# Adjacency pieces cut by destination tile with 8 KB rows, attention matmuls by half batches, and g prepared in eight chunks

## Chip, cores and metric

The kernel runs on one core of a Trainium2 chip. The metric is device time in microseconds (us) for one execution. The engines are TensorE (PE; PEld are its weight loads), VectorE (DVE), ScalarE (ACT), GpSimd (POOL) and SyncE (SP, which issues most transfers). Each runs its own instruction stream in order; streams meet through semaphores.

## The reference, cut to what matters

N = 4096 rows of D = 128 features, and an adjacency matrix adj of 4096 x 4096 int32.

```python
h = logmap0(fun7, c) @ W_att                  # from layernorm(x), W_gcn
e = h @ a_att[:F_] + (h @ a_att[F_:]).T       # score of a pair (i, j)
att = softmax(where(adj > 0, e, -9e15), axis=1)
h_prime = att @ h
emb = proj(elu(h_prime), c)
x = x + expmap0(sigmoid(logmap0(emb, c)), c)
...
logits = layernorm(x) @ Wg + bg               # top 2 of 8 experts
x = x + sum_e w_e * (gelu(xf @ W1[e] + b1[e]) @ W2[e] + b2[e])
```

The score is a sum of a part of i and a part of j, so the part of i cancels in the softmax. What is left for a destination row is a sum over its neighbours j of exp(e_j) times a row, divided by the sum of exp(e_j). The kernel therefore builds one matrix g with the exponentials in its first column and the scaled rows in the other 127, and attention is a product of a 0/1 mask with g.

## The kernel before, in words

There are 32 tiles of 128 rows. Attention handles 4 destination tiles at a time (GB), a batch, so there are 8 batches. For a batch the adjacency arrives in eight **pieces** of 1 MB. Piece q holds, for all four destination tiles, the source tiles 4q to 4q+3; a partition's data in it are four runs of 2 KB. Four buffers (`raw`, RAWS) hold pieces, and SP issues a piece when the mask of the piece four before it is done. DVE turns each piece into a **mask** of 0 and 1 (`make_mask`, L938 to L943), one of eight slots. PE multiplies (`attend_piece`, L518 to L529): per mask four source tiles times two parts of g (a high and a low part, whose sum is the full precision) make eight matmuls of 128x512. So a batch has 64 of them, in one PSUM bank of two in turn, and PE waits for each mask separately.

Behind the last matmul of batch b-1 ACT evicts the sums (`evict`, L726, tile oT). PE then turns them into rows with four small matmuls (`rows_of_sums`, L538 to L544), DVE copies them (`take`, L1125 to L1132), replaces rows without neighbours and divides (`divide`). ACT and DVE go on with elu, norms, roots, a sigmoid, the residual (`residual`), a layernorm and, two and three batches later, the choice of experts (`choice1`, `choice2`) and the places of rows in the experts' lists (`places` on PE, L578 and L581; `place` on DVE, L1244 and following).

All order within an engine is written by hand: each engine has a `batch(b)` that weaves steps of batches b, b-1, b-2 and b-3. On DVE it is: mask 0, exp_bound, mask 1, exp_root (a square root shared with ACT), take, divide, masks 2 and 3, residual, elu, masks 4 and 5, choice1, variance, log_bounds, choice2, norm_scale, log_roots, mask 6, log_scale, mask 7, place. On PE: piece 0, rows of sums, turn (L564), pieces 1 and 2, gate (L570), pieces 3 to 5, places, pieces 6 and 7. On ACT a batch begins with the eviction, followed by the two small activations of exp_norm, that DVE's exp_root waits for, then the elu.

Ahead of batch 1 stands the preparation of g. DVE finds the largest and smallest exponent, writes a flag (L1034) that decides between two paths (the wide one is not taken with these inputs), makes masks 6 and 7 of batch 0, forms two products for the scales (L1039, L1040), and after the branch scales all 32 tiles (L1115), copies the first column (L1119), and subtracts (L1124). ACT copies the high parts (L723), in four pieces of eight tiles. PE runs all high parts of batch 0 over the eight masks, then all low parts. Then PE sums x (L549) and DVE copies that sum (L1312) before its batch 1 begins.

Of the kernel before, what the change touches and what calls it, by code (L numbers as in the profile page):

```python
# [43 lines left out]
NP = 8  # L44
PJ = NT // NP
QW = GB * P
PW = PJ * QW
RAWS = 4
PIECES = NB * NP
AHEAD = NP + RAWS  # L50
ZERO_PIECES = NB - 1
# [27 lines left out]
def gnn_moe_kernel(nc, x_rows, xT_in, adjT, wg_in, wgT_in, wa_in, waT_in, a2_in, gate_in, bg_in, w1_in, b1_in, w2_in, b2_in, out):  # L79
    disp = nc.dram_tensor("disp", [E * REGION + SPARE * P, ROW], F32).ap()  # L80

    unit = nc.dram_tensor("unit", [2 * ZERO_PIECES + 1, P, PW], I32).ap()
    planes = nc.dram_tensor("planes", [TOP * N + (E + SPARE) * P, D], F32).ap()
    with ExitStack() as ctx:  # L84
# [45 lines left out]
        unitz = at("unitz", [P, PW], I32, RAW)[:]  # L130
        unitd = at("unitd", [P, PJ, QW], I32, RAW + 8192)
        unitds = unitd[:].rearrange("p a i -> p (a i)")
# [58 lines left out]
        carry = sb("carry", [P, 1])  # L191
# [48 lines left out]
        s_ww = [sem(f"wide_window_in{k}") for k in range(RAWS)]  # L240
        s_gt = sem("g_tiles")
        s_gf = sem("g_full")
        s_gr = sem("g_rest")
        s_gp = [sem(f"g_part{k}") for k in range(PARTS)]
        s_mask = sem("mask_ready")
        s_at = sem("pieces_done")
# [62 lines left out]
        def _(sp):  # L309
            def batch_rows(b, q):  # L310
                return adjT[bass.ds(GB * b, GB), :, PJ * P * q:PJ * P * (q + 1)].rearrange("k p n -> p k n")

            def piece(slot):
                return raw[:, slot, :].rearrange("p (k n) -> p k n", k=GB)
# [9 lines left out]
            for n in range(RAWS):  # L324
                sp.dma_start(piece(n), batch_rows(0, n)).then_inc(s_adj[n], 16)
# [4 lines left out]
            for n in range(RAWS, AHEAD):  # L330
                sp.wait_ge(s_mask, n - RAWS + 1)
                sp.dma_start(piece(n % RAWS), batch_rows(n // NP, n % NP)).then_inc(s_adj[n % RAWS], 16)

            sp.wait_ge(s_flag, 1)
            wide = sp.value_load(flagi[0:1, 0:1], min_val=0, max_val=1)
            with sp.If(wide > 0):

                for k in range(RAWS):
                    sp.wait_ge(s_adj[k], 16 * (AHEAD // RAWS))
                with sp.Fori(0, NT) as t:  # L340
                    src = adjT[bass.ds(t, 1)].rearrange("a p n -> (a p) n")
                    sp.wait_ge(s_wr, t)
                    sp.dma_start(wide_adj, src).then_inc(s_wa, 16)

                sp.wait_ge(s_wu, 1)
                for n in range(2 * ZERO_PIECES + 1):
                    sp.dma_start(unit[n], unitds if n == ZERO_PIECES else unitz).then_inc(s_wuo, 16)
                sp.wait_ge(s_wuo, 16 * (2 * ZERO_PIECES + 1))
                for n in range(NP, AHEAD):
                    at_n = ZERO_PIECES + n // NP - n % NP  # L350
                    sp.dma_start(raw[:, n % RAWS, :], unit[at_n]).then_inc(s_ww[n % RAWS], 16)
                sp.wait_ge(s_wk, 1)

                for n in range(AHEAD, 2 * NP):
                    at_n = ZERO_PIECES + n // NP - n % NP
                    sp.wait_ge(s_mask, n - RAWS + 1)
                    sp.dma_start(raw[:, n % RAWS, :], unit[at_n]).then_inc(s_adj[n % RAWS], 16)
                with sp.Fori(2, NB) as b:
                    for q in range(NP):
                        src = unit[bass.ds(b + (ZERO_PIECES - q), 1)].rearrange("a p n -> (a p) n")  # L360
                        sp.wait_ge(s_mask, NP * b + (q - RAWS + 1))
                        sp.dma_start(raw[:, q % RAWS, :], src).then_inc(s_adj[q % RAWS], 16)
            with sp.Else():
                for n in range(AHEAD, 2 * NP):
                    sp.wait_ge(s_mask, n - RAWS + 1)
                    sp.dma_start(piece(n % RAWS), batch_rows(n // NP, n % NP)).then_inc(s_adj[n % RAWS], 16)
                with sp.Fori(2, NB) as b:
                    for q in range(NP):
                        src = batch_rows(b, q)
                        sp.wait_ge(s_mask, NP * b + (q - RAWS + 1))  # L370
                        sp.dma_start(piece(q % RAWS), src).then_inc(s_adj[q % RAWS], 16)
# [21 lines left out]
            sp.wait_ge(s_at, PIECES)  # L393
# [82 lines left out]
        def _(pe):  # L476
# [41 lines left out]
            def attend_piece(b, q, par, parts=range(PARTS), wait_sums=True):  # L518

                pe.wait_ge(s_mask, NP * b + q + 1)  # L520
                if q == 0 and wait_sums:
                    pe.wait_ge(s_ev, b - 1)
                edges = mask[:, q, :].rearrange("p (k a i) -> p a k i", k=GB, a=PJ)
                for a in range(PJ):
                    for k in parts:
                        m = mmul(ps[par][:], g[:, k, PJ * q + a, :], edges[:, a],  # L526
                                 start=(q == 0 and a == 0 and k == 0), stop=(q == NP - 1 and a == PJ - 1 and k == PARTS - 1))
                if PARTS - 1 in parts:
                    m.then_inc(s_at, 1)  # L529

            def attend_first():
                for k in range(PARTS):
                    for q in range(NP):
                        if q % 2 == 0:
                            pe.wait_ge(s_gp[k], q // 2 + 1)
                        attend_piece(0, q, 0, (k,), False)
# [48 lines left out]
            def batch(b, par, route=True):  # L585
                attend_piece(b, 0, par, wait_sums=not (isinstance(b, int) and b < 2))
# [890 lines left out]
```

## Time and profile before

| what | value |
|---|---|
| time, median of 3 runs | 487.78 us (485.76 to 487.79) |
| the profiled execution's own time | 487.19 us |
| its span (first to last instruction) | 485.4 us |
| mean granted TensorE clock | 0.848 of full speed |
| adjacency pieces | 64 transfers of 1024 KB, 8.5 us from issue to landing at the median |

The span runs from the first to the last recorded instruction; the execution's own time is 1.8 us more. Preparation, attention and experts follow one another within the span: first attention matmul at 61 us, last eviction of attention sums at about 261 us, experts after it. Busy shares over the whole span mix these stages.

### The profile page before, as it was taken

To read this page: it belongs to the slowest core of one execution; us is meant where nothing else is said; L and a number is where in the kernel's file an instruction comes from. 1 tells how busy PE (TensorE), PEld (TensorE's weight loads), DVE (VectorE), ACT (ScalarE), POOL (GpSimd) and SP (SyncE) were. 2 spreads that over 40 slices of the span, in tenths; PEclk is the share of its full clock that TensorE was granted. 3 is DMA by queue.
4 is the path that set the end of the run, shared out by engine and by line. 5 is a ranking of instruction groups with operands and counts; after the bars stand their busy time and mean duration, and the time that the engine had idled before them with its cause. 6 is when DMAs were issued, how large, how long until landed. Compare 5 with 4: busy or idle time off the path is not lost.

```text
span 485.4 us, 9720 instructions
## 1 busy us (share of the span) xinstructions
PE 324.5 (67%) x2149; PEld 284.5 (59%) x2149; DVE 301.5 (62%) x1195; ACT 269.4 (56%) x998; POOL 176.1 (36%) x242
## 2 busy tenths in 40 slices
PE   1720099798787869597957023069999999999800
PEld 0610077566565757475735022069999999999800
DVE  0597830567687778768775445816666676667435
ACT  1250020174777676667657772038787888878700
POOL 5000000000003518170836336706666766667700
PEclk9975589898997989799987555569999999999965
DMA  3999700599999999899985001312222222222179
GB/s 97 331 388 388 294 1 0 177 364 388 385 383 355 331 360 358 317 371 341 380 342 212 22 28 40 93 45 68 67 65 66 76 71 71 65 66 76 46 230 300
DMA packets 65214, 97.78 MB, mean 201 GB/s; under 512 B 5922, under 2 KB 28704, under 8 KB 64928
## 3 DMA queue, kind: packets, MB, share of 16 engines
q1 hardware_dynamic: 60688, 87.94, 53.3%
q0 software_dynamic: 4496, 9.52, 5.4%
q8 instruction: 10, 0.16, 0.1%
q14 instruction: 20, 0.16, 0.1%
HBM read 85.29 MB, written 12.14 MB: 201 GB/s over the span
## 4 chain that ended last, share of the span: by engine, by line
issue 48%; PE 29%; POOL 17%; SPq 2%; DMA 2%; DVE 0%; POOLq 0%
POOL disp L463 16%; PE ps L635 14%; PE ps L644 13%; SPq L409 2%; PE ps L626 2%; DMA yplane<-planes 1%; DMA disp<-xrow,slot 0%; DMA planes<-ys,yid 0%; DMA xs<-disp 0%; POOL still L454 0%; POOLq L84 0%; POOL spare L425 0%; SPq L390 0%; POOL pad L426 0%; DVE x L1438 0%
## 5 line engine op out<-in xcount | busy, mean ns | idle before, releaser
L526 PE MATMUL ps<-mask,g 128*128 128x512 f32 x512 | 141.0, 432 | 54.5 <-DVE mask L943 36.2
L526 PEld LDWEIGHTS ps<-mask,g 128*128 128x128 f32 x512 | 103.8, 209 | 84.3 <-DVE mask L943 44.0
L454 POOL TENSOR_TENSOR still<-nhalf 128x1 f32<-128x1 f32 x80 | 19.6, 245 | 252.2 <-DVE slot L1257 207.6
L463 POOL DMA_INDIRECT disp<-xrow,slot x64 | 77.3, 1208 | 18.3 <-issue 18.3
L943 DVE TENSOR_SCALAR mask<-raw 128x2048 fp32r<-128x2048 int32 x64 | 77.3, 1226 | 9.7 <-DMA raw<-in_adjT 8.3
L866 ACT ACTIVATE hT<-ps,b1c 128x128 f32<-128x128 f32 x288 | 81.9, 375 | 2.0 <-PE ps L635 2.0
L471 POOL DMA_INDIRECT planes<-ys,yid x72 | 73.1, 1015 | 13.8 <-issue 13.3
L635 PE MATMUL ps<-xsT,w1c 128*128 128x128 f32 x576 | 77.7, 279 | 0.0
L644 PE MATMUL ps<-w2c,hT 128*128 128x128 f32 x576 | 75.8, 275 | 0.0
L635 PEld LDWEIGHTS ps<-xsT,w1c 128*128 128x128 f32 x576 | 71.6, 195 | 0.1
L644 PEld LDWEIGHTS ps<-w2c,hT 128*128 128x128 f32 x576 | 69.9, 192 | 0.0
L1395 DVE TENSOR_SCALAR w1c<-w 128x512 f32 x72 | 31.4, 436 | 46.7 <-issue 32.9
L876 ACT ACTIVATE ys<-ya,xs 128x128 f32<-128x128 f32 x72 | 29.5, 410 | 24.5 <-DVE ya L1410 23.7
L1401 DVE TENSOR_SCALAR w2c<-w 128x512 f32 x72 | 32.2, 447 | 7.9 <-PE ps L644 7.2
L626 PE MATMUL ps<-ident,xs 128*128 128x128 f32 x72 | 20.2, 280 | 18.9 <-DMA xs<-disp 18.9
L882 ACT ACTIVATE xsT<-ps 128x128 f32<-128x128 f32 x72 | 21.9, 304 | 19.3 <-PE ps L626 19.3
L685 ACT ACTIVATE bv<-bv 128x4 f32<-128x4 f32 (+1 forms) x40 | 8.1, 203 | 33.0 <-DVE bv L1161 18.5
L740 ACT ACTIVATE ta<-tk,bv 128x128 f32<-128x128 f32 x32 | 10.2, 391 | 26.0 <-DVE bv L1143 26.0
L1410 DVE TENSOR_TENSOR ya<-ps,b2c 128x128 f32<-128x128 f32 x72 | 20.2, 281 | 3.5 <-PE ps L644 3.5
L626 PEld LDWEIGHTS ps<-ident,xs 128*128 128x128 f32 x72 | 10.5, 146 | 19.3 <-issue 18.0
L698 ACT ACTIVATE sqj<-ps 128x127 bf16<-128x127 f32 x32 | 8.3, 291 | 18.9 <-DVE vec L935 18.9
L564 PE MATMUL ps<-ident,xrow 128*128 128x128 f32 x32 | 5.8, 313 | 18.1 <-ACT xrow L780 18.1
(221 smaller groups left out, 455.6 us busy)
## 6 DMA issues: line engine op xcount, KB each, us to landing
raw<-in_adjT SPq DMA_DIRECT2D x64, 1024.0 KB, 8.5
xs<-disp SPq DMA_DIRECT2D x72, 65.0 KB, 1.9
w<-in_w SPq DMA_DIRECT2D x2, 2048.0 KB, 8.6
yplane<-planes SPq DMA_DIRECT2D x16, 256.0 KB, 4.4
x<-in_x_rows SPq DMA_DIRECT2D x4, 512.0 KB, 11.4
xT<-in_xT SPq DMA_DIRECT2D x4, 512.0 KB, 12.2
out<-x SPq DMA_DIRECT2D x8, 256.0 KB, 4.1
planes<-ys,yid POOLq DMA_INDIRECT x72
```

The source lines that it names most:

```text
L463: pool.indirect_dma_start(disp, bass.IndirectOffsetOnAxis(slot[:, par, i:i + 1], axis=0), xrow[:, par, k, c, :], None).then_inc(s_sc[par], 16)
L471: pool.indirect_dma_start(planes, bass.IndirectOffsetOnAxis(yid[:, j:j + 1], axis=0), ys[:, j, :], None).then_inc(s_yo[j], 16)
L526: m = mmul(ps[par][:], g[:, k, PJ * q + a, :], edges[:, a], start=(q == 0 and a == 0 and k == 0), stop=(q == NP - 1 and a == PJ - 1 and k ...
L626: pe.transpose(ps[(4, 7)[j % 2]][:, 0:P], xs[:, j, 0:D], ident[:]).then_inc(s_T, 1)
L635: m = mmul(ps[j % 4][:, k * P:(k + 1) * P], w1c[:, j % 4, k * P:(k + 1) * P], xsT[:, j % 4, :], start=True, stop=True)
L644: m = mmul(ps[5 + j % 2][:, 0:D], hT[:, j % 4, k * P:(k + 1) * P], w2c[:, j % 4, k * P:(k + 1) * P], start=(k == 0), stop=(k == HK - 1))
L866: m = act.activation(hT[:, j % 4, k * P:(k + 1) * P], ps[j % 4][:, k * P:(k + 1) * P], ACT.Gelu, bias=b1c[:, j % 4, k:k + 1])
L876: act.activation(ys[:, j % 4, :], ya[:, j % 2, :], ACT.Copy, scale=xs[:, j, D:D + 1]).then_inc(s_ys, 1)
L882: act.activation(xsT[:, j % 4, :], ps[(4, 7)[j % 2]][:, 0:P], ACT.Copy).then_inc(s_Tc, 1)
L943: TS(mask[:, q, :], raw[:, q % RAWS, :], 0, None, ALU.is_gt).then_inc(s_mask, 1)
L1395: TS(w1c[:, j % 4, :], w1[:, bass.ds(e * H, H)], 1.0, None, ALU.mult)
L1401: TS(w2c[:, j % 4, :], w2[:, bass.ds(e * H, H)], 1.0, None, ALU.mult)
```

## The change

Four things change.

First, the cut of the pieces. Piece n of batch b is now one destination tile k = n % 4 and one half h of the source tiles (16 tiles), so its rows are single runs of 8 KB. Pieces 0 to 3 are the first half for the four destination tiles, pieces 4 to 7 the second half. A matmul of 128x512 takes one source tile for all four destination tiles, so it now needs four masks: PE's `attend` waits for four masks at once, and the matmuls between two such waits are 32 instead of eight.

Second, the order within a batch. On DVE, masks 2 and 3 stand ahead of the take, and mask 4 ahead of elu. On PE the 64 matmuls are cut 8 | rows of sums, turn | 16 | gate | 8, 16 | places | 16.

Third, the preparation. g is scaled and split in eight chunks of four tiles. DVE scales chunks 0, 2, 4, 6, ACT chunks 1, 3, 5, 7; ACT writes each high part, DVE each low part; PE takes a chunk's high and low part in turn. Masks 6 and 7 of batch 0 stand within the split instead of between the flag and the products.

Fourth, four small loads (gate weights and biases) stand on SP's queue behind the first ten pieces instead of behind the first four. The wide path is adapted too; it is not executed.

```diff
-NP = 8
-PJ = NT // NP
+HALF = NT // 2
+PW = HALF * P
+NP = 2 * GB
 QW = GB * P
-PW = PJ * QW
...
-AHEAD = NP + RAWS
+FIRST = 6
+AHEAD = FIRST + RAWS
+GCH = 4
+NGC = NT // GCH
...
-            def batch_rows(b, q):
-                return adjT[bass.ds(GB * b, GB), :, PJ * P * q:PJ * P * (q + 1)].rearrange("k p n -> p k n")
...
+            def piece(n):
+                b, h, k = n // NP, n % NP // GB, n % GB
+                return adjT[GB * b + k, :, PW * h:PW * (h + 1)]
...
+            def attend(b, h, par, first, last, wait_sums=False):
+
+                edges = mask[:, GB * h:GB * (h + 1), :].rearrange("p k (a i) -> p a k i", a=HALF)
+                if first == 0:
+                    pe.wait_ge(s_mask, NP * b + GB * (h + 1))
+                    if wait_sums:
+                        pe.wait_ge(s_ev, b - 1)
+                for a in range(first, last):
+                    for k in range(PARTS):
...
             def attend_first():
...
+                for h in range(2):
+                    edges = mask[:, GB * h:GB * (h + 1), :].rearrange("p k (a i) -> p a k i", a=HALF)
+                    pe.wait_ge(s_mask, GB * (h + 1))
+                    for c in range(HALF // GCH):
+                        for k in range(PARTS):
+                            pe.wait_ge(s_gp[k], HALF // GCH * h + c + 1)
...
             def batch(b, par, route=True):
-                attend_piece(b, 0, par, wait_sums=not (isinstance(b, int) and b < 2))
+                Q = HALF // 4
+                attend(b, 0, par, 0, Q, wait_sums=not (isinstance(b, int) and b < 2))
                 rows_of_sums(b - 1, 1 - par)
                 if route:
                     turn(b - 3, 1 - par)
-                attend_piece(b, 1, par)
-                attend_piece(b, 2, par)
+                attend(b, 0, par, Q, 3 * Q)
                 if route:
                     gate(b - 3)
-                attend_piece(b, 3, par)
-                attend_piece(b, 4, par)
-                attend_piece(b, 5, par)
+                attend(b, 0, par, 3 * Q, HALF)
+                attend(b, 1, par, 0, 2 * Q)
                 if route:
                     places(b - 3)
-                attend_piece(b, 6, par)
-                attend_piece(b, 7, par)
+                attend(b, 1, par, 2 * Q, HALF)
...
+            def split_g(source):
+                for c in range(NGC):
+                    cs = slice(GCH * c, GCH * (c + 1))
+                    if c % 2 == 0:
+                        if c + 1 < NGC:
+                            for t in range(GCH * (c + 1), GCH * (c + 2)):
+                                source(t).then_inc(s_gu, 1)
+                        act.wait_ge(s_ge0, 1)
+                        act.wait_ge(s_gt, GCH * (c // 2 + 1))
+                    else:
+                        act.wait_ge(s_gu, GCH * (c // 2 + 1))
+                    act.activation(g[:, 0, cs, :], gf[:, cs, :], ACT.Copy).then_inc(s_gp[0], 1)
...
             def evict(b, par):
-                act.wait_ge(s_at, NP * b + NP)
+                act.wait_ge(s_at, 2 * b + 2)
...
                 if not first:
-                    v.wait_ge(s_at, NP * b + (q - NP + 1))
+                    v.wait_ge(s_at, 2 * b + (q // GB - 1))
...
-            make_mask(0, 6, True)
-            make_mask(0, 7, True)
...
+                rows(0)
+                rows(2)
+                low(0)
+                rows(4)
+                low(1)
+                first_masks(6)
+                low(2)
+                rows(6)
+                low(3)
+                first_masks(7)
+                for c in range(4, NGC):
+                    low(c)
...
+                make_mask(b, 2)
+                make_mask(b, 3)
                 take(b - 1)
                 divide(b - 1, elu_steps(b - 1))
-                make_mask(b, 2)
-                make_mask(b, 3)
                 if exp:
                     residual(b - 2, par, est)
+                make_mask(b, 4)
                 elu(b - 1, 1 - par)
-                make_mask(b, 4)
                 make_mask(b, 5)
```

On PE the second half of batch 3 shows it. The rows below are of before, from the wait for mask 5 to the end of the batch; L526 are the attention matmuls, L578 and L581 the places, and `choice_ready` is DVE's signal that the experts of batch 0 are chosen.

```order
L526 MATMUL ps<-mask,g 128x512 [waits mask_ready]
L526 MATMUL ps<-mask,g 128x512 x7
L578 MATMUL ps<-both,ltri 128x8 [waits choice_ready]
L578 MATMUL ps<-both,onesb 128x8
...
L581 MATMUL ps<-both,onesb 128x8 x4
L526 MATMUL ps<-mask,g 128x512 [waits mask_ready]
L526 MATMUL ps<-mask,g 128x512 x7
```

The last two rows come once more for mask 7. The same stretch of the changed kernel, where L527, L584 and L587 are the lines with the same work:

```order
L527 MATMUL ps<-mask,g 128x512 x8
L527 MATMUL ps<-mask,g 128x512 [waits mask_ready]
L527 MATMUL ps<-mask,g 128x512 x15
L584 MATMUL ps<-both,ltri 128x8 [waits choice_ready]
L584 MATMUL ps<-both,onesb 128x8
...
L587 MATMUL ps<-both,onesb 128x8 x4
L527 MATMUL ps<-mask,g 128x512 x16
```

The wait ahead of the 15 matmuls is for mask 7. So before, the places stood ahead of the wait for mask 6; now they stand behind the wait for mask 7 and 16 matmuls, and 16 more follow them.

On DVE the start of a batch shows it, from mask 1 through exp_root to the division. Of before, in batch 3 (L943 is a mask, L1176 to L1180 the root, L1131 and L1132 the take, L1143 the last step of the division):

```order
L943 TENSOR_SCALAR mask<-raw 128x2048 [waits pieces_done,adj_in1]
L1176 RECIPROCAL bt<-bv 128x4 [waits exp_vectors_from_act,exp_vectors_for_act]
L1177 SCALAR_TENSOR_TENSOR bt<-bv,bt 128x4 [waits exp_dve_steps]
L1178 SCALAR_TENSOR_TENSOR bv<-bv,bt 128x4 [waits exp_dve_steps]
L1180 RECIPROCAL bv<-bv 128x4 [waits exp_vectors_for_act]
L1131 COPY tk<-ps 128x258 [waits sums_turned,elu_exp,exp_dve_steps]
L1132 COPY tk<-ps 128x258
...
L1143 RECIPROCAL bv<-tk 128x4 [waits elu_dve_steps]
L943 TENSOR_SCALAR mask<-raw 128x2048 [waits pieces_done,adj_in2]
L943 TENSOR_SCALAR mask<-raw 128x2048 [waits pieces_done,adj_in3]
```

And of the changed kernel, where a mask is L961, the root L1216 to L1220, the take L1171 and L1172, and the division ends at L1183:

```order
L961 TENSOR_SCALAR mask<-raw 128x2048 [waits halves_done,adj_in1]
L1216 RECIPROCAL bt<-bv 128x4 [waits exp_vectors_from_act,exp_vectors_for_act]
L1217 SCALAR_TENSOR_TENSOR bt<-bv,bt 128x4 [waits exp_dve_steps]
L1218 SCALAR_TENSOR_TENSOR bv<-bv,bt 128x4 [waits exp_dve_steps]
L1220 RECIPROCAL bv<-bv 128x4 [waits exp_vectors_for_act]
L961 TENSOR_SCALAR mask<-raw 128x2048 [waits halves_done,adj_in2,exp_dve_steps]
L961 TENSOR_SCALAR mask<-raw 128x2048 [waits halves_done,adj_in3]
L1171 COPY tk<-ps 128x258 [waits sums_turned,elu_exp]
L1172 COPY tk<-ps 128x258
...
L1183 RECIPROCAL bv<-tk 128x4 [waits elu_dve_steps]
```

Masks 2 and 3 stood behind the division and stand now between the root and the take.

## Rows read from the trace of the kernel before

**Rows 1.** The page, busy time of each engine.

```profile
PE 324.5 (67%) x2149; PEld 284.5 (59%) x2149; DVE 301.5 (62%) x1195; ACT 269.4 (56%) x998; POOL 176.1 (36%) x242
```

**Rows 2.** Windows, one batch; columns PE, PEld, DVE, ACT, POOL, PEclk, DMA share, GB/s.

```profile
209.00:234.00 25.00, 20.27 (x102) 16.04 (x101) 19.74 (x73) 17.35 (x62) 9.94 (x9) 0.93 1.02 353
```

**Rows 3.** Waits; total us, count, longest us.

```profile
PE ps L526 <- DVE mask L943: 36.2, 16, 5.7
...
DVE mask L943 <- DMA raw<-in_adjT: 8.3, 9, 1.5
```

**Rows 4.** Timeline of PE; start, us, operation, count [idle before, releaser].

```profile
87.93 3.29 PE L526 MATMUL ps<-mask,g 128*128 128x512 f32 x8 [1.64 <-DVE mask L943]
...
127.93 5.74 PE L526 MATMUL ps<-mask,g 128*128 128x512 f32 x24 [3.21 <-DVE mask L943]
...
203.11 8.04 PE L526 MATMUL ps<-mask,g 128*128 128x512 f32 x24 [5.29 <-DVE mask L943]
210.99 1.06 PE L543 MATMUL ps<-wpost,oT 128*128 128x129 f32 x8
...
218.30 6.07 PE L526 MATMUL ps<-mask,g 128*128 128x512 f32 x24
...
228.23 7.36 PE L526 MATMUL ps<-mask,g 128*128 128x512 f32 x24 [3.44 <-DVE mask L943]
```

**Rows 5.** Timeline of ACT and DVE within one batch.

```profile
209.35 0.60 ACT L726 ACTIVATE oT<-ps 128x512 f32<-128x512 f32 x1 [0.33 <-PE ps L526]
...
211.08 0.18 DVE L1180 RECIPROCAL bv<-bv 128x4 f32<-128x4 f32 x1
...
212.19 0.43 DVE L1131 COPY tk<-ps 128x258 f32<-128x258 f32 x1 [0.93 <-PE ps L543]
...
214.21 2.43 DVE L943 TENSOR_SCALAR mask<-raw 128x2048 fp32r<-128x2048 int32 x2
214.32 1.28 ACT L740 ACTIVATE ta<-tk,bv 128x128 f32<-128x128 f32 x4 [1.20 <-DVE bv L1143]
...
218.79 0.31 ACT L767 ACTIVATE x<-x 128x128 f32 x1 [1.35 <-DVE x L1195]
...
223.07 0.20 ACT L734 ACTIVATE bv<-bv 128x4 f32<-128x4 f32 x1
...
228.17 1.22 DVE L943 TENSOR_SCALAR mask<-raw 128x2048 fp32r<-128x2048 int32 x1
```

**Rows 6.** Tile oT, the evictions: ns of one (least, median, most), first to last.

```profile
L726 ACT ACTIVATE oT<-ps x8: 597/597/599, 77.5 to 260.8; 128x512 f32<-128x512 f32 x8
```

**Rows 7.** Timeline of the preparation of g, all engines, to the start of batch 1.

```profile
42.94 1.23 DVE L943 TENSOR_SCALAR mask<-raw 128x2048 fp32r<-128x2048 int32 x1 [0.63 <-DMA raw<-in_adjT]
...
44.53 0.15 DVE L1034 TENSOR_SCALAR flagi<-mm 128x1 int32<-128x1 f32 x1
...
49.74 0.19 DVE L1040 TENSOR_TENSOR vec<-vec 128x32 f32<-128x32 f32 x1
51.48 8.28 DVE L1115 TENSOR_SCALAR gf<-x,vec 128x128 f32<-128x128 f32 x32 [1.55 <-issue]
59.88 3.90 ACT L723 ACTIVATE g<-gf 128x1024 fp32r<-128x1024 f32 x4 [15.30 <-DVE gf L1119]
60.99 16.49 PE L526 MATMUL ps<-mask,g 128*128 128x512 f32 x64 [18.05 <-ACT g L723]
61.04 4.63 DVE L1124 TENSOR_TENSOR g<-gf,g 128x1024 fp32r<-128x1024 f32 x4 [0.97 <-ACT g L723]
...
84.60 0.28 DVE L1312 COPY ty<-ps 1x128 f32<-1x128 f32 x1 [18.92 <-PE ps L549]
...
86.65 2.36 DVE L943 TENSOR_SCALAR mask<-raw 128x2048 fp32r<-128x2048 int32 x2
```

**Rows 8.** Windows, expert weights after the 2 KB rows; DMA share and GB/s last.

```profile
36.00:48.00 12.00, 0.96 (x3) 0.58 (x3) 8.76 (x28) 0.78 (x3) 0.00 (x0) 0.50 1.05 388
...
249.00:252.00 3.00, 0.10 (x4) 0.00 (x1) 0.74 (x6) 0.00 (x0) 0.00 (x0) 1.00 0.98 410
```

More of the change, by code:

```diff
@@ L324, in _ @@
             for n in range(RAWS):
-                sp.dma_start(piece(n), batch_rows(0, n)).then_inc(s_adj[n], 16)
+                sp.dma_start(raw[:, n, :], piece(n)).then_inc(s_adj[n], 16)
+            for n in range(RAWS, AHEAD):
+                sp.wait_ge(s_mask, n - RAWS + 1)
+                sp.dma_start(raw[:, n % RAWS, :], piece(n)).then_inc(s_adj[n % RAWS], 16)
             sp.dma_start(gatew[:], gate_in).then_inc(s_gw, 16)
@@ L516, in _ @@
                     m.then_inc(s_wo, 1)
[L518 to L528, printed above, removed]
+            def attend(b, h, par, first, last, wait_sums=False):
[6 more added lines that the diff above has]
+                    for k in range(PARTS):
+                        m = mmul(ps[par][:], g[:, k, HALF * h + a, :], edges[:, a],
+                                 start=(h == 0 and a == 0 and k == 0), stop=(h == 1 and a == HALF - 1 and k == PARTS - 1))
+                if last == HALF:
                     m.then_inc(s_at, 1)
             def attend_first():
[L532 to L536, printed above, removed]
+                for h in range(2):
[4 more added lines that the diff above has]
+                            pe.wait_ge(s_gp[k], HALF // GCH * h + c + 1)
+                            for a in range(GCH * c, GCH * (c + 1)):
+                                m = mmul(ps[0][:], g[:, k, HALF * h + a, :], edges[:, a],
+                                         start=(h == 0 and a == 0 and k == 0), stop=(h == 1 and a == HALF - 1 and k == PARTS - 1))
+                    m.then_inc(s_at, 1)
             def rows_of_sums(b, par):
@@ L718, in _ @@
                     act.activation(ex_row, sc_row, ACT.Exp).then_inc(s_we, 1)
-            for c in range(4):
-                cs = slice(CH * c, CH * c + CH)
-                act.wait_ge(s_gf, c + 1)
-                act.activation(g[:, 0, cs, :], gf[:, cs, :], ACT.Copy).then_inc(s_gp[0], 1)
+                act.wait_ge(s_wu, 1)
+                split_g(lambda t: act.activation(gf[:, t, 1:D], gf[:, t, 1:D], ACT.Copy))
+            with act.Else():
+                act.wait_ge(s_gs, 1)
+                split_g(lambda t: act.activation(gf[:, t, 1:D], x[:, t, 1:D], ACT.Identity,
+                                                 scale=vec[:, 24, t:t + 1], bias=vec[:, 10, t:t + 1]))
             def evict(b, par):
-                act.wait_ge(s_at, NP * b + NP)
+                act.wait_ge(s_at, 2 * b + 2)
                 act.activation(oT[:, par, :], ps[par][:], ACT.Copy).then_inc(s_ev, 1)
@@ L1098, in wide_softmax @@
                 end.settle()
-                end.did(TS(mask[:, 0, :], unitds, 0, None, ALU.is_gt))
-                for q in range(1, NP):
-                    end.did(TS(mask[:, q, :], unitz, 0, None, ALU.is_gt))
-                v.wait_ge(s_wv, end.base + end.n)
-                TS(carry[:], nhalf[:], 0.0, None, ALU.add).then_inc(s_wu, 1)
-                for k in range(RAWS):
-                    v.wait_ge(s_ww[k], 16)
-                TS(carry[:], nhalf[:], 0.0, None, ALU.add).then_inc(s_wk, 1)
+                for q in range(NP):
+                    end.did(TS(mask[:, q, :], unitz[:, 0:PW], 0, None, ALU.is_gt))
@@ new lines, in wide_softmax, with split_g, rows, low @@
+                end.settle()
+                for k in range(GB):
+                    end.did(TS(mask[:, k, k * P:(k + 1) * P], unitd, 0, None, ALU.is_gt))
+                end.settle()
+                TS(carry[:, 0:1], nhalf[:], 0.0, None, ALU.add).then_inc(s_wu, 1)
+                for k in range(AHEAD - NP):
+                    v.wait_ge(s_ww[k], 16)
+                v.wait_ge(s_wuo, 16 * 3)
+                TS(carry[:, 0:1], nhalf[:], 0.0, None, ALU.add).then_inc(s_wk, 1)
+            def split_g(source, first_masks):
+                v.tensor_copy(gf[:, :, 0], vec[:, 23, :]).then_inc(s_ge0, 1)
+                def rows(c):
+                    for t in range(GCH * c, GCH * (c + 1)):
+                        source(t).then_inc(s_gt, 1)
+                def low(c):
+                    cs = slice(GCH * c, GCH * (c + 1))
+                    if c % 2 == 0:
+                        v.wait_ge(s_gt, GCH * (c // 2 + 1))
+                    else:
+                        v.wait_ge(s_gu, GCH * (c // 2 + 1))
+                    v.wait_ge(s_ge0, 1)
+                    v.wait_ge(s_gp[0], c + 1)
+                    TT(g[:, 1, cs, :], gf[:, cs, :], g[:, 0, cs, :], ALU.subtract).then_inc(s_gp[1], 1)
+                rows(0)
[10 more added lines that the diff above has]
+                    low(c)
```

92 lines of the change are left out of this document (38 added, 54 removed).

## The prediction

> **What bounds the kernel now.** The busy line of the page comes first [rows 1]: no engine is busy for more than 67% of the span, so no engine's total explains the time and the stages have to be read apart. I look at two: the preparation of g before the first attention batch, and the seven batches after it. In the windows of one such batch DVE works 19.7 us and PE 20.3 us of 25 us [rows 2]: both sit idle in turn. The list of waits names the partner: PE waits 36 us for masks, while DVE waits only 8 us for adjacency pieces [rows 3]. So the batches are a chain that runs around DVE, PE and ACT, not a stream limited by transfers.
>
> The chain is read from one batch [rows 4, 5]. ACT evicts the sums of batch b-1 at 209.35, and its two small activations behind that let DVE do the square root, whose last step is at 211.08. PE turns the sums into rows (210.99), DVE takes them at 212.19, and from there to the end of mask 7 (228.17 + 1.22 = 229.39) 17.2 us pass on DVE. PE starts its last two pieces at mask 6 (228.23), and the next eviction follows. From the first to the last eviction [rows 6] and the start of batch 1 at 86.65 [rows 7], a batch takes (260.8 - 86.65)/7 = 24.9 us.
>
> The preparation is a second chain [rows 7]. DVE scales 32 tiles from 51.48 on, ACT copies high parts from 59.88 and PE starts at 60.99, for 16.49 us. DVE then waits until 84.60 for the sum over x, so batch 1 begins 86.65 - 77.48 = 9.2 us after the first attention's last matmul.
>
> **The change in the preparation.** Masks 6 and 7 no longer stand between the flag (end 44.68) and the two scale products (end 49.93); only the products' 0.45 us stay. The 0.63 us that mask 5 waits for its piece go too, I think, because the 512 KB bias load no longer goes ahead of that piece; bounds 0 and 0.63. So the products end at 44.5, and with the same 1.55 us of branch, scaling begins at 46.05 instead of 51.48. The first high part needs four tile scalings on ACT (1.28, the row of four such activations [rows 5]) and a copy of half the former size (3.90/8 = 0.5): PE starts at 47.9 instead of 60.99, 13.1 us earlier. Its 64 matmuls I leave at 16.49 us, which puts their end at 64.4. That holds if parts arrive in time: DVE's share is 16 scalings (8.28/2), eight low parts (4.63), two masks (2.36) and the first column (0.2), 11.3 us plus about 0.9 of waits, so the last low part is there at 58.3, well before PE needs it; mask 7, which the second half needs about 56, is there at 55.6. Batch 1 begins 9.2 later, at 73.6: a gain of 13 us. If PE starved or ran at the rate of a cold start throughout (3.29/8 = 0.41 each [rows 4]), 64 matmuls would take 26 us and the gain would be 3.
>
> **The change in a batch.** PE now waits for four masks at once. Three things that DVE waits for move behind PE work.
>
> First, the take of batch b-1 stands behind rows_of_sums, and that behind eight matmuls that need mask 3; masks 2 and 3 had to go ahead of it. What hid PE's start before (PE had piece 0 and 1 to work on while DVE divided) is gone. Second, place stands behind mask 7 on DVE but behind 16 matmuls that start only at mask 7 on PE: DVE stops there for about 6 us, and whatever is queued behind it, the next four masks included, stops too. Third, the eviction now comes 32 matmuls after mask 7 instead of 16, and ACT's root activations stand behind the eviction, so the square root between mask 1 and mask 2 waits for it.
>
> The longest way around the loop, eviction to eviction, priced by rows:
> - eviction to the end of the square root, unchanged: 209.35 to 211.08 + 0.18, 1.9 [rows 5]
> - masks 2 and 3: 2.4 (the row at 214.21) [rows 5]
> - eight matmuls after an idle stretch: 3.3 (the row at 87.93; 2.1 at the rate of the rows without one) [rows 4]
> - rows_of_sums and the step to the take: 210.99 to 212.19, 1.2
> - take to the end of mask 7: 17.2, less masks 2 and 3 (2.35), plus a new wait of 1.0 for the squares, 15.85. The wait: from the division on ACT needs 223.07 - 214.32 less its idle 1.35, 7.4 us, until the squares of y are there; DVE's own work in that stretch was 8.9 (214.21 to about 223.1), and without the two masks it is 6.5 [rows 5]
> - 32 matmuls after an idle stretch and the places between them: 24 took 8.04 and 7.36, mean 7.7; the last eight a third of 6.07 less the overlap, 1.8; places 0.5: 10.0 [rows 4]
> - to the eviction: 0.1
>
> The sum is 34.7 us against 24.9. Batch 1 lacks the first step and the routing: four masks 4.7, 3.3, 1.2, 15.85 less 2.7 of choices, 9.4: 31.7. Batch 2 lacks the routing too, I take 1.5 off.
>
> Costs I take at nothing: the new piece shape, because in this loop each piece lands behind waits that are longer than a transfer (if DVE never waited, 8 KB rows could matter, below); matmuls that read masks 8 KB apart, for which no row exists (runs stay 128 elements; the upper bound is the slow rate of rival C); the four small loads moved on SP's queue behind piece 9, first needed after batch 1. After the last eviction nothing is changed, and I carry that stretch over.
>
> **Sum.** Last eviction at 73.6 + 31.7 + 6 x 34.7 - 1.5 = 312.0 instead of 260.8: 51.2 us later, of which 13 are already taken off. The profiled execution took 487.2 us (the median of the runs shown is 0.6 higher), so 538.
>
> **Rivals.**
> B, PE at the upper clock level in both halves. For: runs of matmuls become longer, 32 instead of 8 or 24, and one run after 3.21 us of idle kept its rate (24 in 5.74, row at 127.93). Against: 24 took 8.04 after 5.29 us of idle and 7.36 after 3.44, but 6.07 with none [rows 4], and the changed loop idles PE about 4.4 us before the first half (eviction, root, two masks) and about 9 before the second (15.85 less its last 24 matmuls of the first half and the gate). It saves 1.2 and 1.6 per batch, 7 x 2.8 = 20: 519. The Trainium skill, Perfetto Trace Analysis, Matmul Optimizations, asks for matmuls executed back to back in batches because the engine scales with its use; by that rule alone longer runs would give B.
>
> C, PE at the lower level throughout: 32 matmuls at 0.41 are 13.2 instead of 9.5, 7 x 3.7 = 26 more, and up to 10 in the preparation: 564 to 574.
>
> D, on the other side: the new waits are absorbed, batches keep 24.9 us, and only the 13 us of the preparation count: 474. It decides if less than 13/7 = 1.9 us per batch is added. For it speaks that DVE has 5 us of idle time in a batch of 25 [rows 2], which new waits could replace rather than add to. Against: place alone adds more than 4 even at the upper rate (16 matmuls at 6.07/24 = 0.25), and nothing queued on DVE can pass it.
>
> E, transfers. The stretch with 2 KB rows moved 388 GB/s at a DMA share of 1.05, the expert weights with longer rows 410 at 0.98 [rows 8]: per share 370 and 418. If pieces set the pace, eight would take 8 x 2.4 = 19 us, DVE's 19.7 of work would be the floor, and seven batches would lose 7 x 5.2 = 36 on top of D: 438. Against: DVE waits 8 us in all for pieces. The Trainium skill, Perfetto Trace Analysis, DMA Optimizations, holds that going from 2 KB to 8 KB can improve throughput much, for a kernel that is bound by DMA; by that rule E, but the waits of this trace do not show such a kernel.
>
> **Chances.** Forecast 0.70 (527 to 552: my steps are good to about 1.8 us a batch), B 0.12, C 0.10, D 0.05, E 0.03. The range 512 to 570 takes in B and most of C and leaves D and E out. About 0.5% is what a measurement can tell from no change: faster by more 0.07, within it 0.02, slower by more 0.91.
>
> **What would show it.** Right: DVE idle 4 to 7 us before place with PE as releaser, idle 3 to 5 before the take, first attention matmul near 48, first mask of batch 1 near 74, evictions about 34.7 apart. Wrong: evictions 25 to 28 apart; a gap before place under 2; PE starved while g is built, so that batch 1 starts after 80; or DVE waiting mostly for pieces.

## The result: 10.8% slower, and the profile after

The changed kernel takes 539.54 us (median of 4 runs, 538.83 to 540.86) against 487.21 of the kernel before in the same comparison: a ratio of 1.108, 95% interval 1.105 to 1.112. The forecast was 538, with a range of 512 to 570.

The page's busy line answers to [rows 1]. The span grew by 52 us. Against that PE's sum grew by 10 us, ACT's by 6.5, and DVE's fell by 5, so most of the 52 us are waiting.

```profile
PE 334.6 (62%) x2149; PEld 294.3 (55%) x2149; DVE 296.2 (55%) x1180; ACT 275.9 (51%) x1018; POOL 172.0 (32%) x242
```

The list of waits of the changed kernel (total us, count, longest) answers to [rows 3].

```profile
PE ps L527 <- DVE mask L961: 88.2, 13, 10.1
...
DVE tk L1171 <- PE ps L549: 33.2, 7, 5.1
DVE rowid L1287 <- PE ps L587: 30.4, 5, 6.4
...
DVE mask L961 <- issue: 0.6, 2, 0.5
```

PE's wait for masks grew from 36.2 to 88.2 us. DVE's wait for PE at the take (L1171) grew from 6.5 to 33.2 us, and at place (L1287), where it did not wait before, it now waits 30.4. At the first step of the root (L1216) it waits 24.0 us for ACT instead of 10.1. No mask waits for a piece any more: the row of 8.3 us in [rows 3] is gone.

The preparation of g in the timeline of all engines (start, us, operation, idle before and releaser), against [rows 7]:

```profile
43.91 0.19 DVE L1056 TENSOR_TENSOR vec<-vec 128x32 f32<-128x32 f32 x1
...
44.72 1.64 ACT L740 ACTIVATE gf<-x,vec 128x127 f32<-128x127 f32 x4 [1.07 <-DVE vec L1056]
...
46.71 1.15 ACT L728 ACTIVATE g<-gf 128x512 fp32r<-128x512 f32 x2 [0.35 <-DVE gf L1163]
...
47.49 16.87 PE L540 MATMUL ps<-mask,g 128*128 128x512 f32 x64 [4.75 <-ACT g L728]
...
64.39 0.60 ACT L744 ACTIVATE oT<-ps 128x512 f32<-128x512 f32 x1 [8.78 <-PE ps L540]
...
73.52 4.63 DVE L961 TENSOR_SCALAR mask<-raw 128x2048 fp32r<-128x2048 int32 x4
```

PE starts at 47.49 (forecast 47.9, before 60.99) and is never starved: 64 matmuls in 16.87 us. Batch 1 begins at 73.52 (forecast 73.6, before 86.65), 13.1 us earlier.

One batch, eviction to eviction, from the timelines of ACT, DVE and PE, against [rows 4, 5]:

```profile
208.28 0.60 ACT L744 ACTIVATE oT<-ps 128x512 f32<-128x512 f32 x1 [4.90 <-PE ps L527]
...
210.00 0.18 DVE L1220 RECIPROCAL bv<-bv 128x4 f32<-128x4 f32 x1
210.21 2.36 DVE L961 TENSOR_SCALAR mask<-raw 128x2048 fp32r<-128x2048 int32 x2
212.63 3.53 PE L527 MATMUL ps<-mask,g 128*128 128x512 f32 x8 [4.39 <-DVE mask L961]
216.00 1.05 PE L549 MATMUL ps<-wpost,oT 128*128 128x129 f32 x8
...
217.16 0.43 DVE L1171 COPY tk<-ps 128x258 f32<-128x258 f32 x1 [4.58 <-PE ps L549]
...
226.70 0.17 DVE L1193 TENSOR_SCALAR bv<-bv 128x4 f32<-128x4 f32 x1 [0.85 <-ACT sqj L767]
...
231.53 1.22 DVE L961 TENSOR_SCALAR mask<-raw 128x2048 fp32r<-128x2048 int32 x1
...
232.80 5.52 PE L527 MATMUL ps<-mask,g 128*128 128x512 f32 x16 [8.96 <-DVE mask L961]
...
238.53 3.88 PE L527 MATMUL ps<-mask,g 128*128 128x512 f32 x16
238.71 0.19 DVE L1287 TENSOR_TENSOR rowid<-ps,run 128x32 f32<-128x32 f32 x1 [5.96 <-PE ps L587]
...
242.45 0.60 ACT L744 ACTIVATE oT<-ps 128x512 f32<-128x512 f32 x1 [4.85 <-PE ps L527]
```

Read it as a relay. Other engines work beside it, but the loop passes from one to the next: ACT (eviction) and DVE (root, masks 2 and 3), PE (eight matmuls and the rows), DVE (take to mask 7, with ACT's elu and squares between), PE (32 matmuls). Each start on it stands right behind the end that it waited for. The term by term comparison:

| stretch | forecast | measured | from the rows |
|---|---|---|---|
| eviction to end of the root | 1.9 | 1.9 | 208.28 to 210.18 |
| masks 2 and 3 | 2.4 | 2.4 | to 212.57 |
| eight matmuls | 3.3 | 3.4 | 212.63 to 216.00 |
| rows, step to the take | 1.2 | 1.2 | to 217.16 |
| take to end of mask 7 | 15.85 | 15.6 | to 232.75 |
| 32 matmuls and places | 10.0 | 9.6 | 232.80 to 242.41 |
| sum | 34.7 | 34.2 | 208.28 to 242.45 |

All evictions (tile oT of the changed kernel, against [rows 6]):

```profile
L744 ACT ACTIVATE oT<-ps x8: 597/597/598, 64.4 to 310.6; 128x512 f32<-128x512 f32 x8
```

The last one comes at 310.6 (forecast 312.0, before 260.8). From there to the end of the span are 226.9 us against 224.6 before. The six later evictions come 34.0 to 34.6 us apart, 34.3 on the mean.

### The profile page after: what moved, and what is told of

It is laid out like the page before. It is cut to its first block, busy times and chain, and to the rows that moved or that the text cites. A ratio compares the mean times of both kernels' runs of the same rounds, so it can differ in the third digit from the quotient of the medians.

```text
span 537.5 us, 9695 instructions
## 1 busy us (share of the span) xinstructions
PE 334.6 (62%) x2149; PEld 294.3 (55%) x2149; DVE 296.2 (55%) x1180; ACT 275.9 (51%) x1018; POOL 172.0 (32%) x242
## 4 chain that ended last, share of the span: by engine, by line
issue 54%; PE 26%; POOL 14%; DMA 2%; SPq 2%; DVE 1%; POOLq 0%
POOL disp L463 13%; PE ps L639 13%; PE ps L648 12%; SPq L409 2%; PE ps L630 2%; DMA yplane<-planes 1%; DMA disp<-xrow,slot 0%; DMA planes<-ys,yid 0%; DMA xs<-disp 0%; DVE x L1478 0%; DVE x L1480 0%; POOL still L454 0%; POOLq L87 0%; POOL spare L425 0%; SPq L390 0%
## 5 line engine op out<-in xcount | busy, mean ns | idle before, releaser
L527 PE MATMUL ps<-mask,g 128*128 128x512 f32 x448 | 132.5, 456 | 92.6 <-DVE mask L961 88.2
L527 PEld LDWEIGHTS ps<-mask,g 128*128 128x128 f32 x448 | 97.5, 224 | 119.4 <-DVE mask L961 83.5
L639 PE MATMUL ps<-xsT,w1c 128*128 128x128 f32 x576 | 79.5, 283 | 0.1
L961 DVE TENSOR_SCALAR mask<-raw 128x2048 fp32r<-128x2048 int32 x64 | 77.2, 1222 | 1.3 <-issue 0.6
L463 POOL DMA_INDIRECT disp<-xrow,slot x64 | 71.5, 1117 | 18.3 <-issue 18.3
L744 ACT ACTIVATE oT<-ps 128x512 f32<-128x512 f32 x8 | 4.8, 597 | 45.3 <-PE ps L527 36.6
L748 ACT ACTIVATE xlT<-ps 128x512 f32<-128x512 f32 x6 | 3.6, 599 | 37.4 <-PE ps L570 37.4
L1171 DVE COPY tk<-ps 128x258 f32<-128x258 f32 x8 | 3.4, 427 | 33.2 <-PE ps L549 33.2
```

The costliest lines, as they stand in the source:

```text
L463: pool.indirect_dma_start(disp, bass.IndirectOffsetOnAxis(slot[:, par, i:i + 1], axis=0), xrow[:, par, k, c, :], None).then_inc(s_sc[par], 16)
L527: m = mmul(ps[par][:], g[:, k, HALF * h + a, :], edges[:, a], start=(h == 0 and a == 0 and k == 0), stop=(h == 1 and a == HALF - 1 and k = ...
L639: m = mmul(ps[j % 4][:, k * P:(k + 1) * P], w1c[:, j % 4, k * P:(k + 1) * P], xsT[:, j % 4, :], start=True, stop=True)
L961: TS(mask[:, q, :], raw[:, q % RAWS, :], 0, None, ALU.is_gt).then_inc(s_mask, 1)
```

## The experiments

The theory: the kernel is a loop through eviction, take and mask 7. The change puts eight more matmuls, which need masks 2 and 3, ahead of the take, and twice as many matmuls behind mask 7; both lengthen the loop, the preparation shortens its start, and DVE's wait at place lies beside the loop. The rivals: place itself sets the batch; the moved masks do; transfers do; the clock does.

**The preparation alone**, in the kernel before. Beside the new preparation and the move of the small loads, which are taken from the change, PE's first batch is cut by the old pieces:

```diff
             def attend_first():
-                for k in range(PARTS):
-                    for q in range(NP):
-                        if q % 2 == 0:
-                            pe.wait_ge(s_gp[k], q // 2 + 1)
-                        attend_piece(0, q, 0, (k,), False)
+                for q in range(NP):
+                    edges = mask[:, q, :].rearrange("p (k a i) -> p a k i", k=GB, a=PJ)
+                    pe.wait_ge(s_mask, q + 1)
+                    for k in range(PARTS):
+                        pe.wait_ge(s_gp[k], q + 1)
+                        for a in range(PJ):
...
```

> The kernel before with the new preparation of g and the new place of the small loads; pieces, masks and batches as before. My theory: the 13 us that the preparation gains do not depend on the cut of the pieces, so the first attention matmul is near 47.5 us, batch 1's first mask near 74, batches stay 24.9 us apart, and the time is 474 (471 to 478). Rival: the gain belongs to the 8 KB pieces (masks 6 and 7 come late without them, PE starves), then batch 1 begins after 78 and the time is above 478.

Measured: 472.59 us (468.57 to 474.77), ratio to the kernel before 0.969 (0.963 to 0.976). Its timeline:

```profile
46.55 17.36 PE L541 MATMUL ps<-mask,g 128*128 128x512 f32 x64 [4.74 <-ACT g L731]
...
73.09 2.36 DVE L964 TENSOR_SCALAR mask<-raw 128x2048 fp32r<-128x2048 int32 x2
```

PE starts at 46.55 and batch 1 at 73.09, and the later evictions come 25.2 us apart on the mean. So the preparation brings its gain without the new pieces, and the rest of the change costs about 67 us (539.5 - 472.6). This version beats both kernels.

**Places ahead of the second half**, in the changed kernel:

```diff
-                attend(b, 1, par, 0, 2 * Q)
                 if route:
                     places(b - 3)
+                attend(b, 1, par, 0, 2 * Q)
                 attend(b, 1, par, 2 * Q, HALF)
```

> The changed kernel with the places put ahead of all matmuls of the second half. My theory: DVE's wait before place (30 us in five batches) lies beside the 32 matmuls that set the loop, so it goes away, DVE then waits at the square root instead, and only the 0.4 us of the places leave the tail: evictions 33.8 apart instead of 34.2, time 537 (534 to 540). Rival: the wait for place is itself what lengthens the batch, then the five batches with it lose 6 us each and the time is near 509.

Measured: 536.69 us (536.12 to 536.78). DVE's timeline in a batch:

```profile
196.85 0.18 DVE L1287 TENSOR_TENSOR rowid<-ps,run 128x32 f32<-128x32 f32 x1
...
207.59 0.18 DVE L1216 RECIPROCAL bt<-bv 128x4 f32<-128x4 f32 x1 [5.77 <-ACT bv L689]
```

Place (L1287) no longer waits, and the first step of the root (L1216) waits 5.77 us instead, for the eviction that comes no earlier. A wait of 30.4 us was removed whole, and 2.9 us came of it. Not even the expected 0.4 us a batch shows: the later evictions come 34.0 to 34.4 us apart instead of 34.0 to 34.6, 0.8 us less in all six. The rest of the difference between the two traces, whose spans are 3.1 us apart, lies 1.1 us before the first eviction and 1.2 behind the last, in stretches that this edit does not touch. The rival that place sets the batch is out.

**Rows of sums first**, in the changed kernel:

```diff
+                rows_of_sums(b - 1, 1 - par)
                 attend(b, 0, par, 0, Q, wait_sums=not (isinstance(b, int) and b < 2))
-                rows_of_sums(b - 1, 1 - par)
                 if route:
                     turn(b - 3, 1 - par)
```

> The changed kernel with the rows of sums ahead of the first eight matmuls of a batch. My theory: eight matmuls (3.5) and the step from rows to take (1.2) leave the loop, evictions 29.5 to 30.5 apart instead of 34.2, time 507 (503 to 516). Rival: place, or the pieces' arrival, sets the batch; then the time stays within 535 to 540.

Measured: 517.78 us (515.68 to 518.42): a gain, but two thirds of the expected one. The waits show what I had left out:

```profile
ACT xlT L748 <- PE ps L570: 31.1, 6, 6.7
...
DVE ty L1188 <- ACT ta L762: 14.0, 7, 2.7
```

ACT's copy of the turned rows (L748) stands ahead of the elu on ACT's queue, and waits for the turn (L570), which still stood behind the eight matmuls on PE. So DVE waited for elu (L1188), up to 2.7 us a batch and 14.0 in all, against 2.6 in the changed kernel. The next run moves the turn as well.

**Rows and turn first**:

```diff
+                rows_of_sums(b - 1, 1 - par)
+                if route:
+                    turn(b - 3, 1 - par)
                 attend(b, 0, par, 0, Q, wait_sums=not (isinstance(b, int) and b < 2))
-                rows_of_sums(b - 1, 1 - par)
-                if route:
-                    turn(b - 3, 1 - par)
```

> The changed kernel with rows of sums and turn both ahead of the first eight matmuls. The run with the rows alone kept 32.0 to 32.9 us between the later evictions, because ACT's copy of the turned rows waited behind those matmuls and elu behind it, 2.6 us on DVE per batch. My theory: with the turn ahead too that wait goes, batches come to about 30 and the time to 507 (502 to 511). Rival: DVE waits for ACT's elu all the same, since the take itself is what came earlier; then 515 to 519.

Measured: 510.96 us (508.06 to 513.42), 28.6 less than the changed kernel and at the upper edge of what was expected. The wait for elu is back to 2.6 us in all and gone from this batch. In its place DVE's timeline has two smaller ones, for the gate's logits and for a transfer out of the rows:

```profile
203.69 0.19 DVE L1258 TENSOR_TENSOR lg<-ps,bgb 128x32 f32<-128x32 f32 x1 [1.19 <-PE ps L576]
...
208.78 0.16 DVE L1249 TENSOR_TENSOR bv<-bv 128x4 f32<-128x4 f32 x1 [0.99 <-DMA disp<-xrow,slot]
```

**The second half in two pairs of destination tiles**, in the changed kernel. A matmul of 128x256 takes two destination tiles, so the first 32 need masks 4 and 5 alone:

```diff
+            def attend_pair(b, par, j, first, last):
+                edges = mask[:, GB + 2 * j:GB + 2 * j + 2, :].rearrange("p k (a i) -> p a k i", a=HALF)
+                if first == 0:
+                    pe.wait_ge(s_mask, NP * b + GB + 2 * j + 2)
+                for a in range(first, last):
+                    for k in range(PARTS):
+                        m = mmul(ps[par][:, 2 * P * j:2 * P * (j + 1)], g[:, k, HALF + a, :], edges[:, a],
...
-                attend(b, 1, par, 0, 2 * Q)
+                attend_pair(b, par, 0, 0, HALF)
+                attend_pair(b, par, 1, 0, 2 * Q)
                 if route:
                     places(b - 3)
-                attend(b, 1, par, 2 * Q, HALF)
+                attend_pair(b, par, 1, 2 * Q, HALF)
```

> The changed kernel with the second half's matmuls cut into two groups of 128x256: the first 32 wait for mask 5 and cover two destination tiles, the other 32 wait for mask 7 and cover the other two, so that half as many columns stand behind mask 7. My theory: those set the loop; 32 matmuls of half the width take between 3.9 (half of the fast rate) and 6.3 us (the 0.195 of a weight load each) in place of 9.6, so 2.7 to 5 less per batch and 505 to 521. Rival: the tail is hidden behind DVE's wait for place, or the added weight loads eat the gain; then 535 or more.

Measured: 514.23 us (511.1 to 516.09), 25.3 less. PE's timeline:

```profile
207.02 4.09 PE L538 MATMUL ps<-mask,g 128*128 128x256 f32 x32 [0.46 <-DVE mask L973]
...
215.50 3.68 PE L538 MATMUL ps<-mask,g 128*128 128x256 f32 x16 [4.40 <-DVE mask L973]
...
219.40 2.15 PE L538 MATMUL ps<-mask,g 128*128 128x256 f32 x16
```

Behind mask 7 stand now 215.50 to 221.55, 6.1 us instead of 9.6, and the later evictions come 31.1 us apart on the mean instead of 34.3. The tail behind the last mask is on the loop.

**PE kept busy ahead of the second half**, in the changed kernel, with 28 matmuls whose result nothing reads, and then with 39:

```diff
                 attend(b, 0, par, 3 * Q, HALF)
+                for i in range(28):
+                    mmul(ps[7][:], g[:, 0, i, :], g[:, 1, 0:GB, :], start=(i == 0), stop=(i == 27))
                 attend(b, 1, par, 0, 2 * Q)
```

> The changed kernel with 28 more matmuls of 128x512 on g alone, into an unused bank, behind the first half of a batch, so that PE idles less before the wait for mask 7 (extra work, nothing reads it). My theory: the first 16 matmuls behind that wait took 5.5 us and the next 16 3.9 because PE had idled 9 us; busy, they take 3.9 too, 1.6 less per batch, evictions 32.6 apart, time 528 (525 to 532). Rival: the slower half comes from its masks or from other engines' work; then the time stays at 539, or rises to 545 and more if the added matmuls outlast the idle time.

Measured with 28: 535.98 us (534.37 to 537.31), the expected gain not reached. PE's timeline:

```profile
220.41 6.51 PE L602 MATMUL ps<-g 128*128 128x512 f32 x28
229.54 5.49 PE L527 MATMUL ps<-mask,g 128*128 128x512 f32 x16 [2.62 <-DVE mask L963]
```

The windows of the same run (PE, PEld, DVE, ACT, POOL busy, PEclk, DMA share, GB/s):

```profile
227.00:229.50 2.50, 0.00 (x0) 0.00 (x0) 2.45 (x4) 2.48 (x6) 0.00 (x0) 1.00 0.12 26
229.55:231.00 1.45, 1.45 (x4) 1.16 (x5) 0.00 (x0) 1.44 (x3) 0.00 (x0) 0.50 0.86 226
```

After 2.62 us of idle time the next 16 matmuls still took 5.49 us, at a granted clock of 0.50, the lower level of 1.2 GHz. That left open whether the clock or the new masks made them slow; hence the 39.

> As the run with 28 added matmuls, but 39 of them, so that PE does not idle ahead of the wait for mask 7 at all (28 left 2.5 us of idle, and the next matmuls still ran at a granted clock of 0.50). My theory: the clock then stays at 1.00 behind the wait, the first 16 matmuls take 3.9 instead of 5.5, time 528 (525 to 532). Rival: what ran before does not matter and the first matmuls on new masks are slow anyway; then 535 to 541.

Measured with 39: 532.28 us (531.82 to 532.72), a gain of 7.3, just short of the expected range, whose slow end was 532. PE's timeline:

```profile
218.63 9.00 PE L602 MATMUL ps<-g 128*128 128x512 f32 x39
227.73 3.94 PE L527 MATMUL ps<-mask,g 128*128 128x512 f32 x16
...
231.87 3.88 PE L527 MATMUL ps<-mask,g 128*128 128x512 f32 x16
```

The window of the first 16 (columns as above):

```profile
227.75:229.70 1.95, 1.95 (x9) 1.60 (x10) 0.00 (x0) 1.94 (x5) 0.00 (x0) 1.00 0.87 260
```

With no idle time the same matmuls take 3.94 us at a granted clock of 1.00, on masks as new as before, so it is the clock, and the tail falls by 1.6 us as expected. The evictions fell by only 1.1 on the mean (33.2 from 34.3 apart). Part of the difference shows in the trace: in three of the batches the take waited 5.7 us for the rows instead of 4.6 to 4.8, and the matmuls of the rows (L549) took 1.92 us, against 1.05 to 1.58 in the changed kernel; the granted clock around them was 0.50 in two of these batches and 0.55 in the third.

**Both cures together**, rows and turn first and the second half in pairs, in the changed kernel (its diff is that of the two runs above).

> The changed kernel with both cures: rows of sums and turn ahead of a batch's first matmuls (alone 511.0, 28.6 less), and the second half cut in two groups of 128x256 (alone 514.2, 25.3 less). My theory: the eight matmuls ahead of the take and the matmuls behind mask 7 are two stretches of one loop, so the two gains add up: 539.5 - 28.6 - 25.3 = 486 (482 to 492), batches near 27.8 (31 minus 3.2). Rival: each cure lets the same next bound show (DVE's own work with ACT's steps), so together they give little more than one: 500 and more.

Measured: 485.17 us (median of 10 runs, 482.6 to 488.12), ratio to the kernel before 0.999 (0.996 to 1.001). The two gains add up to what was forecast, 486: they are two stretches of one loop. The later evictions come 26.7 us apart on the mean (27.8 expected), but unevenly, 24.5 to 29.6. A batch of 29.3 us and the next, of 25.4, differ by 1.6 us in the first 16 matmuls behind mask 7, which were granted 0.50 in the one and 1.00 in the other:

```profile
194.97 3.78 PE L538 MATMUL ps<-mask,g 128*128 128x256 f32 x16 [5.62 <-DVE mask L973]
...
222.48 2.17 PE L538 MATMUL ps<-mask,g 128*128 128x256 f32 x16 [2.35 <-DVE mask L973]
```

**The masks moved alone**: the kernel before with the new preparation, and DVE's batch in the order of the change:

```diff
+                make_mask(b, 2)
+                make_mask(b, 3)
                 take(b - 1)
                 divide(b - 1, elu_steps(b - 1))
-                make_mask(b, 2)
-                make_mask(b, 3)
                 if exp:
                     residual(b - 2, par, est)
+                make_mask(b, 4)
                 elu(b - 1, 1 - par)
-                make_mask(b, 4)
```

> The kernel before with the new preparation (472.6 alone) and with the changed kernel's DVE order too: masks 2 and 3 ahead of the take, mask 4 ahead of elu; PE and the pieces as before. My theory: the two masks only change places with the division on the same loop, so this order by itself costs little (a wait of up to 1 us for the squares, less 0.9 us that the take no longer waits): 473 (470 to 479). Rival: the take that comes 2.4 us later is what made the change slow: 2.4 in each of seven batches, 489.

Measured: 473.10 us (471.57 to 474.34), as without it (472.59). The order on DVE costs nothing by itself in a kernel whose PE starts a batch with mask 0; the rival that the moved masks set the batch (489) is out.

**Another order of the kernel before**, with the new preparation, to make more of it. DVE's order changes too, as told below. On PE:

```diff
-                attend_piece(b, 0, par, wait_sums=not (isinstance(b, int) and b < 2))
                 rows_of_sums(b - 1, 1 - par)
                 if route:
                     turn(b - 3, 1 - par)
-                attend_piece(b, 1, par)
-                attend_piece(b, 2, par)
+                attend_piece(b, 0, par, wait_sums=not (isinstance(b, int) and b < 2))
                 if route:
                     gate(b - 3)
...
```

> The kernel before with the new preparation (472.6 as measured alone) and another order in a batch: PE has rows, turn, piece 0, gate, pieces 1 to 3, places, pieces 4 to 7; DVE has the residual ahead of masks 2 and 3, choice1 ahead of mask 4, masks 5, 6 and 7 around log_scale. My theory: the loop through eviction, take and mask 7 loses the matmuls between eviction and take, and ACT gets its inputs earlier; batches of about 23.5 instead of 25, time 463 (458 to 468). Rival: DVE's own work and the pieces at 2.7 us each already set the batch; then 470 to 476.

Measured: 470.15 us (469.18 to 472.25) against 472.59 of the preparation alone, whose runs overlap with these; ratios to the kernel before 0.969 (0.962 to 0.975) and 0.969 (0.963 to 0.976). My theory fell: the later evictions come 25.2 us apart on the mean, as without the new order. The time lies in the rival's range (470 to 476), and masks wait 9.2 us for pieces instead of 4.6, which fits the rival; that pieces and DVE's work set the batch there was not shown by a run.

## Why the prediction was right, by its own steps

**The preparation** was right in mechanism and in its sum: 13 us forecast, 13.1 measured, shown alone by the first experiment. Inside the sum terms cancel. Scaling began at 44.72 instead of 46.05: the step from the products to the first scaling, taken as 1.55 us, was 0.6 on ACT. Against that ACT's four scalings took 1.64 us instead of 1.28, its copy waited 0.35 for DVE's scalings, a wait that the sum lacks, and the 64 matmuls took 16.87 instead of 16.49.

**The loop** was right: 34.2 us against 34.7, with no term off by more than 0.4. Taking off the eight matmuls, the rows and the turn gave 28.6 us, halving the columns behind mask 7 gave 25.3, and both together 54.4 (539.5 - 485.2). Of about 67 us that the change loses beside its preparation these two account for most. The last 12 (485.2 against 473.1 of the run with the moved masks and the old pieces) were not taken apart by a run. In the two traces, whose spans are 13.5 us apart, 1.9 us lie before the first eviction, 10.6 in the seven batches behind it and 1.0 after the last; what differs in the batches are PE's four-mask waits, the halved matmuls and the piece shape, and which of these costs what stays open. One difference shows in the waits: with both cures DVE stands 7.0 us in all ahead of its masks 6 and 7 (four waits, the longest 3.2) for transfers out of the rows, with the moved masks alone not at all. The layout of the masks, a cost taken at nothing, is not on the list: at a granted clock of 1.00 the matmuls of the changed kernel take 0.243 us each (16 in 3.88), against 0.253 before (24 in 6.07) [rows 4].

**Smaller errors.** Batch 1 took 31.4 us (73.52 to 104.9) against 31.7. The 1.5 us that I took off for batch 2 did not show. Together the last eviction came 1.4 us earlier than forecast, and the stretch behind it, which I carried over unchanged, was 2.3 us longer. That the total was met to 1.5 us is in part luck, since these two cancel in part. The stretch behind the last eviction is the same work in all twelve traces and took 224.6 to 227.3 us.

**Place** I named among three things that lengthen a batch, and against rival D I argued that place alone adds more than 4 us. That argument was wrong, though the sum did not contain it: the wait is there, 6 us long as forecast, but it runs beside the tail, and its removal moved it to the root.

**Rival D** (the new waits absorbed) did not happen: the later evictions come 34.3 us apart on the mean, not 24.9.

**Rival B** (the upper clock level in both halves) did not happen. The windows of the changed kernel show the second half behind its wait, and the transfers of the preparation:

```profile
36.00:42.00 6.00, 0.37 (x1) 0.08 (x1) 5.59 (x21) 0.46 (x2) 0.00 (x0) 0.50 0.99 392
...
232.80:235.50 2.70, 2.70 (x6) 2.15 (x7) 0.00 (x0) 2.66 (x8) 0.00 (x0) 0.50 0.90 303
235.50:238.30 2.80, 2.80 (x16) 2.10 (x15) 0.00 (x0) 2.08 (x7) 0.00 (x0) 0.87 0.95 386
238.50:242.40 3.90, 3.90 (x23) 2.93 (x20) 3.12 (x8) 0.00 (x0) 2.17 (x3) 1.00 0.10 38
```

The first stretch behind the wait is granted 0.50, the last 1.00 (2.4 GHz). What B was worth is measured in part: with the 39 added matmuls the second half got 1.6 us a batch shorter, as forecast, but only 1.1 of it reached the evictions. The Trainium skill, Perfetto Trace Analysis, Matmul Optimizations, asks for matmuls back to back; the run with 39 added matmuls agrees (16 matmuls in 3.94 instead of 5.52 us). Longer runs alone did not bring it: the 32 matmuls of the changed kernel came behind 8.96 us of idle time. **Rival C** fails on the same rows.

**Rival E** (transfers). The new pieces take a smaller share of the DMA engines for the same bytes per second: 392 GB/s at 0.99, where the kernel before moved 390 at 1.05 in the same window. The waits of masks for pieces (8.3 us in all) went to nothing, but batches also got longer; where they are short again, masks wait 2.0 us in all for 8 KB rows (both cures) and 2.2 for 2 KB rows (masks moved alone). The Trainium skill, Perfetto Trace Analysis, DMA Optimizations, holds that going from 2 KB to 8 KB can improve throughput much where a kernel is bound by DMA. These traces show no such gain (392 against 390) and a kernel that is not so bound.

## What to carry to other kernels

When one tile of data is cut another way, ask first how many of the new pieces the consumer needs before it can start, and how much work it has left after the last one: here a wait for four masks instead of one put eight matmuls ahead of the step that everything waits for, and 16 more behind the last mask. Sum the longest way around the loop; a wait that lies beside it (30 us at place) was worth next to nothing here, however long its row in the list of waits. When a step is moved ahead, look at what stands before its consumer on every queue: moving the rows without the turn only handed the wait to ACT.

## What the runs showed of the hardware that was not expected

A short idle time can cost the clock, but need not. In the run with 28 added matmuls, PE idled 2.62 us and the next matmuls were granted 0.50, although the idle stretch itself was listed at 1.00. In the kernel before, the 24 matmuls at 127.93 kept their rate after 3.21 us of idle time [rows 4], while 32 matmuls at 115.56, after only 1.79 us, took 9.16 us and were granted 0.50 from 117 to 119. So the length of the gap alone does not decide; what does was not settled.

At a granted clock of 1.00, matmuls of 128x256 took about half of the time of those of 128x512 (32 in 4.09 us, 0.128 each, against 3.88 us for 16, 0.243), although each has a weight load of its own. The weight loads took 0.121 us each there (32 in 3.88), not the 0.195 of that run's expectation. The 6.1 us behind mask 7 came near its upper bound all the same, because the first 16 there ran at 0.51 and took 3.68 us, against 2.15 for the next 16.
